# The second block of C is copied out of its bank by ScalarE instead of VectorE

## The diff under test

ScalarE copies block 1 of C (`c1`) directly after block 0 (`c0`); VectorE's copy, which stood between the scan of the log-decays and the last tile's decayed scores, is gone. The four copies share one semaphore.

```diff
-    cta_ready = sig("c_by_act_ready", 3)
-    ctd_ready = sig("c_by_dve_ready")
+    cta_ready = sig("c_ready", NP)
...
-                   "c0": (cta_ready, 1), "c1": (ctd_ready, 1), "c2": (cta_ready, 2), "c3": (cta_ready, 3)}
+                   "c0": (cta_ready, 1), "c1": (cta_ready, 2), "c2": (cta_ready, 3), "c3": (cta_ready, 4)}
...
-        if key in ("c0", "c2", "c3"):
+        if key in ("c0", "c1", "c2", "c3"):
             act.wait_ge(fr_done.sem, fdone(f, key))
...
-        if key == "c1":
-            dve.wait_ge(fr_done.sem, fdone(f, "c1"))
-            if due(f - 2):
-                dve.wait_ge(yy_done.sem, yy_done.of((f - 2) * TG + TG - 1))
-            DVE.tensor_copy(ct[par][:, 1, :], fr.bank("c1")[:]).then_inc(ctd_ready.sem, 1)
...
             pe.wait_ge(cta_ready.sem, cta_ready.of(g))
-            pe.wait_ge(ctd_ready.sem, ctd_ready.of(g))
...
             dve_front(dve, f, fu, fr, "a")
-            dve_front(dve, f, fu, fr, "c1")
         dve_scores(dve, t, tp)
...
-        for key in ("a", "parts", "zheld", "c1", "xt"):
+        for key in ("a", "parts", "zheld", "xt"):
```

More of the change, by code:

```diff
@@ L1609, in sync_program @@
         sp.wait_ge(part_ready.sem, part_ready.of(G_LAST))
-        sp.wait_ge(ctd_ready.sem, ctd_ready.of(G_LAST))
+        sp.wait_ge(cta_ready.sem, cta_ready.of(G_LAST))
         sp.wait_ge(xt_ready.sem, xt_ready.of(G_LAST))
```

## What the kernel has to compute

```python
h = rmsnorm(layernorm(x)); proj = h @ w_in_proj          # z, x, B, C, dt
x = silu(causal_conv(x)); dt = softplus(dt @ w_dt + b_dt) # dt averaged over each head
# 8 heads, state 64; lcs = cumsum(dt * A)
G = einsum('blhn,bihn->bhli', C_c, B_c)
intra = einsum('bhli,bihp->blhp', M * G, x_c)             # M = exp(differences of lcs), masked
inter = einsum('blh,blhn,bhpn->blhp', exp(lcs), C_c, state)
y = (intra + inter + x * D) * silu(z)
x = x + layernorm(residual + rmsnorm(y) @ w_out_proj)
x = x + layernorm(sum over the top 2 of 8 experts of relu(x @ W1 + b1) @ W2 + b2, weighted)
```

## Where the time went without the edit

| | |
|---|---|
| median of 3 (lowest to highest) | 966.87 us (964.68 to 967.68) |
| profiled execution, its own time | 968.28 us |
| its span in the profile | 966.5 us |
| TensorE matmuls busy | 762.5 us (79%) |
| VectorE busy | 728.0 us (75%) |
| ScalarE busy | 673.5 us (70%) |
| GpSimd busy | 588.3 us (61%) |
| chain that ended last, by engine | PE 40%, DVE 17%, issue 14%, POOL 11%, ACT 8%, DMA 6% |

### Profiler output for the unedited kernel

The page is one execution under the profiler, slowest core; times in us unless marked ns, Lnnn a source line. Parts: engine busy times, 40 slices in busy tenths (PEclk is TensorE's granted clock), DMA queues, the critical chain, the costliest instruction groups (busy, mean ns, idle before and its releaser), DMA issues.

```text
span 966.5 us, 23988 instructions
## 1 busy us (share of the span) xinstructions
PE 762.5 (79%) x7431; PEld 631.8 (65%) x7431; DVE 728.0 (75%) x2183; ACT 673.5 (70%) x1561; POOL 588.3 (61%) x877
## 2 busy tenths in 40 slices
PE   4699999999999999999999999875149878786000
PEld 2487887877777777777777778664039777786000
DVE  5677879898998998989989999856427555554275
ACT  4678889878887787878877888442049777674165
POOL 4244434466666676757666666557537777777465
PEclk9899999999999999999999999885559999888555
DMA  7000000000000000000000000131224333332485
GB/s 203 14 2 4 4 3 4 7 17 18 17 15 22 13 18 18 17 18 17 18 18 16 19 16 18 30 115 38 85 73 122 102 102 101 100 106 60 140 243 152
DMA packets 60014, 50.84 MB, mean 53 GB/s; under 512 B 10438, under 2 KB 53729, under 8 KB 59888
## 3 DMA queue, kind: packets, MB, share of 16 engines
q1 hardware_dynamic: 51248, 32.23, 12.4%
q0 software_dynamic: 8640, 17.06, 5.4%
HBM read 25.76 MB, written 23.37 MB: 51 GB/s over the span
## 4 chain that ended last, share of the span: by engine, by line
PE 40%; DVE 17%; issue 14%; POOL 11%; ACT 8%; DMA 6%; SPq 2%; POOLq 0%; DVEq 0%; ACTq 0%
POOL expert_results L1941 8%; PE bank L849 6%; PE bank L646 4%; PE bank L921 4%; PE bank L648 3%; PE bank L647 3%; PE bank L833 3%; DMA expert_results<-moe_y,moe_dest 3%; ACT m L1997 3%; PE bank L835 2%; PE bank L904 2%; DVE mg L1019 2%; PE bank L867 2%; DMA rows<-csplit 2%; DVE xt L759 2%
## 5 line engine op out<-in xcount | busy, mean ns | idle before, releaser
L1941 POOL DMA_INDIRECT expert_results<-moe_y,moe_dest x142 | 140.8, 991 | 58.0 <-issue 39.0
L1282 POOL DMA_INDIRECT expert_rows<-xall,row_index x128 | 140.6, 1099 | 36.1 <-issue 25.1
L1010 POOL TENSOR_TENSOR y<-y,zt 128x256 f32<-128x256 f32 x64 | 47.0, 734 | 136.0 <-issue 83.5
L933 ACT ACTIVATE m<-bank 128x512 f32<-128x512 f32 x128 | 69.3, 593 | 71.8 <-PE bank L835 71.8
L646 PE MATMUL bank<-thi,whi 128*128 128x512 f32 x224 | 105.1, 469 | 8.0 <-ACT bt L687 4.5
L1916 PE MATMUL bank<-moe_w,moe_hid 128*128 x568 | 82.8, 291 | 26.8 <-DVE moe_y L1934 22.2
L1019 DVE TENSOR_TENSOR mg<-bank,m 128x512 f32<-128x512 f32 x128 | 82.4, 686 | 24.2 <-PE bank L849 23.6
L1916 PEld LDWEIGHTS bank<-moe_w,moe_hid 128*128 128x128 f32 x568 | 72.9, 200 | 34.1 <-issue 33.4
L648 PE MATMUL bank<-thi,wlo 128*128 128x512 f32 x224 | 89.6, 400 | 0.0
L647 PE MATMUL bank<-tlo,whi 128*128 128x512 f32 x224 | 89.5, 399 | 0.0
L972 POOL TENSOR_TENSOR ysum<-ysq 128x128 f32<-128x128 f32 x64 | 35.7, 558 | 73.8 <-ACT ysq L956 73.8
(11 more groups left out here) (233 smaller groups left out, 2367.4 us busy)
## 6 DMA issues: line engine op xcount, KB each, us to landing
moe_block_in<-expert_rows SPq DMA_DIRECT2D x71, 132.0 KB
moe_w_parts<-expert_results SPq DMA_DIRECT2D x12, 512.0 KB, 4.2
out_dram<-m SPq DMA_DIRECT2D x16, 256.0 KB, 2.5
expert_results<-moe_y,moe_dest POOLq DMA_INDIRECT x142, 2.3
parts<-csplit SPq DMA_DIRECT2D x128, 4.0 KB
rows<-csplit SPq DMA_DIRECT2D x128, 4.0 KB
expert_rows<-xall,row_index POOLq DMA_INDIRECT x128, 2.4
moe_w<-expert_results SPq DMA_DIRECT2D x4, 512.0 KB, 6.1
```

Of the source, the lines that this page charges most:

```text
L933: SE.activation(m[:, hf * HH:(hf + 1) * HH, :], banks[2 + hf][:].rearrange("p (h l) -> p h l", l=P), ACT.Exp).then_inc(m_ready.sem, 1)
L1282: PL.indirect_dma_start(buckets, bass.IndirectOffsetOnAxis(row_index[:, k, t:t + 1], 0), xall[:, t, :], None).then_inc(scattered, 16)
L1941: PL.indirect_dma_start(back_d, bass.IndirectOffsetOnAxis(dest[:, b % BACK, n:n + 1], 0), yout[:, b % BACK, n, :], None, bounds_check=2 * ...
```

## Measured

About level: a run takes 0.32% less time than it did.

| | before | after |
|---|---|---|
| median us (lowest to highest, runs) | 965.59 (963.13 to 970.66, 20) | 962.57 (959.81 to 966.68, 20) |
| ratio, 95% interval | | 0.9968 (0.9954 to 0.9982) |
| profiled execution / its span, us | 968.28 / 966.5 | 963.46 / 961.7 |
| VectorE busy, us | 728.0 | 720.7 |
| ScalarE busy, us | 673.5 | 682.3 |

The change gains 3.0 us (1.7 to 4.4). Both kernels were timed once more in a later session, 12 and 23 runs: 962.18 against 967.21 us, ratio 0.9951 (0.9933 to 0.9970).

What follows compares the result with a forecast made beforehand. In 11 groups TensorE's first decay products wait for rows from the split, until ScalarE's `h` and its transposes bind: 11 x 0.68 = 7.5 us, start perhaps 0.3, part maybe lost, so 7 us taken: 960 us (955.5 to 967.5).

Steps and rivals of the forecast that it cites:

- the start: Before the loop and in groups without scatters: no gain in those groups, perhaps 0.3 us at the start.
- The copy in the loop buys nothing directly: Before the decayed scores: VectorE still idles 0.47 us until line 849's scores end; ScalarE's 0.79 us idle fits the copy.
- the split would end near 417.4 instead of 418.4: Log-decay split after the decayed scores: with `xw` delayed to about 417.4, it ends about 1.0 us earlier, 0.68 us usable.
- The premise about scatters: GpSimd's scatter beside the split: it appears to let VectorE through, as a clamp started 0.42 us into one took 0.69 us.
- The worth of an earlier split: TensorE's 0.68 us wait for row copies, usable before ScalarE's `h` binds: 11 groups x 0.68 = 7.5 us.

## Review

### Why the prediction was right in its direction and half wrong in its reasons

The prediction forecast 960 us (955.5 to 967.5) against 966.9 us, a gain of 7 us, nearly all in the loop; measured were 962.57 us and a gain of 3.0 us (4.7 us when both kernels were timed again in a later session). The range and the direction held, the size was about twice too large, and the reason was mostly not the one given: what was to give 7 us in the loop gave well under 1 us, and what was put at 0.3 us gave most. That the time fell into the range is in that sense luck.

**The main cause that the traces show is the start.** Before the loop, VectorE's copy stood in the chain that TensorE's first transposes wait for: copy, then `xt`, the row constants, the router's centred weights. (A "cast" below is the first of the two instructions by which VectorE splits the log-decays, one such pair a group.) Taking it out shortens the way from the first cast to these transposes from 6.27 to 4.62 us in the first pair of profiles and from 5.85 to 4.62 us in the second, 1.2 to 1.7 us. With the copy moved there alone, the kernel took 962.45 us, ratio to the kernel before 0.9945 (0.9930 to 0.9960): all of the change's gain. With it moved in the loop alone, the kernel took 965.10 us in the same session. Among the runs with a mean granted clock of 0.914 and above the first gained 2.7 us, the second 0.7 us and the whole change 3.1 us on average. The prediction put 0.3 us on the start. It is the term that was mis-sized: it counted neither the copy's 0.69 us nor the 0.53 to 1.07 us that VectorE, in program order, waited for TensorE's product with the rest of the chain standing behind it. That wait was 0.53, 0.95 and 1.07 us in the three executions in which TensorE ran at 1.2 GHz until 0.71, 1.65 and 1.90 us after the first cast.

**The copy in the loop buys nothing directly: right.** The forecast was that VectorE waits for the scores in any case. VectorE's idle time before the decayed scores went from 0.47 to 2.21 us, and ScalarE took the copy into its idle time before `xtok` (0.79 to 0.31 us).

**The step that failed: "the split would end near 417.4 instead of 418.4".** The forecast was that ScalarE's added copy delays GpSimd, so that its product `xw` starts only when VectorE's split of the log-decays (a cast and a subtraction) is done, and the split, no longer held by `xw`, ends 1.0 us earlier in each group with scatters. GpSimd did move by 0.49 us as forecast, but the split's end moved from 2.82 to 2.75 us behind the start of the decayed scores. The cast went from a median of 614 to 766 ns, the subtraction from 954 to 742 ns. The forecast wanted 0.23 and 0.29 us, since the cast now starts inside a scatter, and a clamp that started inside one had run at its usual 0.69 us. The premise about scatters is not what fell: with a second scatter in the place of `xw`, the cast took 0.22 us in nine of 11 groups, although it started 0.42 us into the first scatter, as it does after the change. With `xw` next behind the scatter, the cast ends 0.20 us after the scatter's recorded end. So a recorded start of `xw` behind that of the cast did not free the cast; what GpSimd had next did matter. The Trainium skill, "SBUF — State Buffer", section "Who interferes with whom", says that VectorE and GpSimd share one pair of SBUF ports as an exclusive lock, that a cast can be among the VectorE instructions that take it, and that the one to issue first has it for the whole instruction. The traces agree that one can hold up the other (the cast takes 0.22 us beside two scatters, 0.41 to 0.77 us with `xw` beside or next, and `xw` 0.78 us beside the split but 2.07 us where it met VectorE's later work), but by its recorded start `xw` came 0.60 us after the cast, and the cast was late even so; why, no run here shows.

**The worth of an earlier split: right.** The prediction took 0.68 us a group in 11 groups, about 7.5 us, for TensorE's wait for the copied rows of the split, until ScalarE's `h` binds. With both scatters put behind `xw` and the decay, the split ends 0.8 us earlier, TensorE waits for `h` and, in nine of the 11 groups, no more for the rows, the groups take 38.28 instead of 38.98 us, and the kernel took 956.27 us. The size is in part luck: the 0.68 us is the idle time of one group that waits longer than most (0.50 us). It came out near because the idle time understates the delay, which in most groups is some 0.75 us from start to start. What the change itself collects of it is 0.08 us a group: the median distance of two casts is 39.05 to 39.09 us where VectorE copies in the loop (three profiles) and 38.97 to 38.98 us where ScalarE does (three). Over the whole loop the two pairs of profiles of before and after differ by 0.17 and 0.57 us.

**What stays open.** The start and the loop make 1.8 us in either pair of profiles (1.68 and 0.17; 1.23 and 0.57). That fits the 3.0 us (1.7 to 4.4) of the first session and falls short of the 4.7 us (2.9 to 6.5) of the later one. With the change in the loop alone, the start took 6.38 us again and yet 3.0 us (1.5 to 4.5) were gained, of which the loop in its trace shows 0.2 to 0.4 us. Part of the rest goes together with TensorE's granted clock: it was below 0.914 on the mean in 31 of 50 runs of the kernel before and in 5 of 32 of the kernel after, and two executions of the kernel before had 10 us and none at the lower level in the last group, with 4.2 us between them from the last cast to the end. But among runs of like clock the part before the loop still gained 2.7 us, where the traces show 1.2 to 1.7 us; whether that is more than the scatter of four runs is open too. Whether the change makes such stretches rarer by a mechanism, and where in the span the other runs have them, was not settled.

### What to carry to other kernels

Read the program ahead of a loop as its own stage: one small copy there, in program order behind a wait, delayed everything behind it by over a microsecond, while the fifteen like it in the loop cost less than that together, by the traces. When a forecast hangs on two engines no longer running side by side, look at what each issues next, not only at what the rows show at that moment. And when a shift frees one wait, check the next one: with `xw` moved back, the split was fast and TensorE waited for `xw` instead.

### What the runs showed of the hardware that was not expected

- A cast on VectorE that started 0.42 us into an indirect DMA's issue on GpSimd took 0.22 us when another such DMA came next, and 0.77 us when a tensor instruction came next, whose recorded start was 0.60 us after the cast's. Started 0.68 us into the first of two such DMAs, it took 0.36 us.
- The same kernel ran its last group with 10 us at TensorE's lower clock level in one execution and none in another. In the 5 us before the fall (616.94 to 621.94) TensorE had been busy for 3.24 us, and for 3.53 us in the same stretch of the execution that kept the higher level. The Trainium skill, "TensorE: Matmul & The Clock Gate", section "Part 1: The HAM clock gate", says of the rise after a kernel's start that its point varies from run to run, because the hardware's timing of it does not start anew with the kernel. Whether the same lies behind a fall in mid-kernel, as here, no run here shows.
